# Attention on transposed scores, with the reciprocal of a whole bank of broadcast sums on VectorE

**Profile.** One profiled execution on the slowest core, in us unless ns is written; L12 is line 12 of the kernel. 1 busy time (PEld: TensorE's weight loads), 2 busy tenths in 40 slices (PEclk: granted clock), 3 DMA queues, 4 the chain that ended last, 5 costly groups with the idle time before them and its releaser, 6 DMA issues. The chain is left out here.

```text
span 3008.8 us, 43231 instructions
## 1 busy us (share of the span) xinstructions
PE 2943.3 (98%) x14720; PEld 2419.5 (80%) x14720; DVE 1606.8 (53%) x2886; ACT 1290.0 (43%) x2924; POOL 787.5 (26%) x394
## 2 busy tenths in 40 slices
PE   7999998999998999999999999999999999999999
PEld 6888887888887788888888888888888888887777
DVE  5300334410233767667667667667667667666552
ACT  3211222211123657556556557556556556555210
POOL 4112555310552403203203203203203202200411
PEclk9999999999999999999999999999999999999999
DMA  5222444321443301101001101101101101100311
GB/s 192 74 81 74 134 135 145 116 80 46 126 140 97 113 18 50 36 15 51 32 18 51 32 18 47 36 18 44 39 18 43 40 18 43 40 8 1 114 61 49
DMA packets 160424, 187.79 MB, mean 62 GB/s; under 512 B 7616, under 2 KB 114112, under 8 KB 160192
## 3 DMA queue, kind: packets, MB, share of 16 engines
q1 hardware_dynamic: 72080, 134.49, 13.8%
q10 hardware_dynamic: 88112, 50.34, 5.6%
HBM read 138.68 MB, written 46.14 MB: 61 GB/s over the span
## 5 line engine op out<-in xcount | busy, mean ns | idle before, releaser
L906 ACT ACTIVATE pt_hi<-ps_p 128x512 fp32r<-128x512 f32 x768 | 460.1, 599 | 708.8 <-PE ps_p L805 705.9
L960 DVE TENSOR_TENSOR pt_lo<-ps_p,pt_hi 128x512 fp32r<-128x512 f32 x768 | 529.8, 690 | 364.3 <-ACT pt_hi L906 363.3
L951 DVE TENSOR_REDUCE mx<-ps_s 128x1 f32<-128x512 f32 x768 | 524.0, 683 | 19.4 <-PE ps_s L52 14.4
L885 ACT ACTIVATE pr<-ps_s,nm 128x512 f32<-128x512 f32 x768 | 524.3, 683 | 19.8 <-issue 12.9
L50 PE MATMUL ps_u<-w_hi,kv_hi 128*128 128x512 f32 x1280 | 510.8, 399 | 21.3 <-DVE kv_lo L428 13.0
L52 PE MATMUL ps_u<-w_hi,kv_lo 128*128 128x512 f32 x1280 | 501.0, 391 | 0.0
L51 PE MATMUL ps_u<-w_lo,kv_hi 128*128 128x512 f32 x1280 | 500.2, 391 | 0.0
L805 PEld LDWEIGHTS ps_p<-ident,pr 128*128 128x128 f32 x3072 | 382.3, 140 | 105.2 <-issue 0.6
L805 PE MATMUL ps_p<-ident,pr 128*128 128x128 f32 x3072 | 461.0, 272 | 0.0
L435 DVE TENSOR_REDUCE ss<-sq 128x4 f32<-128x512 f32 x112 | 77.0, 687 | 599.5 <-ACT sq L346 599.5
L50 PE MATMUL ps_s<-kq 128*128 128x512 f32 x768 | 356.5, 464 | 19.5 <-POOL kq L738 10.9
(11 more groups left out here) (143 smaller groups left out, 4114.8 us busy)
## 6 DMA issues: line engine op xcount, KB each, us to landing
stage_a<-in_w_kvq SPq DMA_DIRECT2D x48, 1024.0 KB, 5.5
q_s<-ev ACTq DMA_DIRECT2D x64, 256.0 KB, 2.3
stage_b<-q_s SPq DMA_DIRECT2D x64, 256.0 KB, 2.6
stage_b<-in_wo SPq DMA_DIRECT2D x32, 512.0 KB, 3.5
k_s<-ev ACTq DMA_DIRECT2D x48, 256.0 KB, 2.3
v_s<-vev ACTq DMA_DIRECT2D x48, 256.0 KB, 2.3
stage_b<-k_s SPq DMA_DIRECT2D x16, 768.0 KB, 4.4
stage_b<-v_s SPq DMA_DIRECT2D x16, 768.0 KB, 4.2
```

What stands on the lines that cost most here:

```text
L885: nc.scalar.activation(pr[:, n % 2, i, c * CW:(c + 1) * CW], ps_s[:, y % RB, :], ACT.Exp, bias=nm[:, n % 2, i:i + 1], accum_out=rs[:, n % ...
L906: nc.scalar.activation(pt_hi[:, j % 2, :], ps_p[:, j % 2, :], ACT.Copy).then_inc(s_phi, 1)
L951: nc.vector.reduce_max(mx[:, n % 2, i, c:c + 1], ps_s[:, s % RB, :], AX.X).then_inc(s_max, 1)
L960: nc.vector.tensor_tensor(pt_lo[:, j % 2, :], ps_p[:, j % 2, :], pt_hi[:, j % 2, :].bitcast(F32), ALU.subtract).then_inc(s_plo, 1)
```

**Timings so far.**

| what | before |
|---|---|
| median of 3 runs | 3004.56 us (3004.04 to 3011.23) |
| span of the profiled execution | 3008.8 us |
| TensorE matmul busy | 2943.3 us, 98% |
| VectorE busy | 1606.8 us, 53% |
| ScalarE busy | 1290.0 us, 43% |
| GpSimd busy | 787.5 us, 26% |

**Computes.**

```python
def attention(latents, context, Wq, Wk, Wv, Wo, q_norm_w, k_norm_w):   # 32 heads, 8 KV heads, head size 128
    kv = concatenate([context, latents], axis=1)                       # 1536 keys
    q, k, v = latents @ Wq, kv @ Wk, kv @ Wv                           # split into heads
    q, k = rms_norm(q, q_norm_w), rms_norm(k, k_norm_w)
    probs = softmax(einsum('bhgqd,bhkd->bhgqk', qg, k) / sqrt(128))    # 4 query heads share a KV head
    return einsum('bhgqk,bhkd->bhgqd', probs, v).reshape(...) @ Wo

x = x + attention(layernorm(x), ctx, ...)
x = x + experts(layernorm(x), A, B, Wr)     # top 16 of 64 experts of rank 16
```

**Change tried.** The attention now computes scores transposed, keys on the partitions, so the exponentials are already in the form that the product with the values wants, and no probabilities are transposed. The row maximum is taken from an extra high-high product in the old orientation. Its negative, on a diagonal, is multiplied by ones into the score bank ahead of the first four key tiles; tiles 4 to 11 add the difference to the tile four before (the projections now store key differences), so a bank is accumulated three times over. ScalarE takes each exponential twice, once in full precision and once rounded; GpSimd subtracts them for the low part. VectorE sums the exponentials over key tiles in three block sums, each of four tiles; two matmuls with ones sum over the partitions and broadcast, and VectorE takes the reciprocal of that 128x512 bank in two halves. GpSimd multiplies the output by it. The projections store keys, queries and values already split, and the attention loads them without a split. The core of the diff, shortened:

```diff
@@ projections: keys as differences, outputs stored as high and low @@
+                        if t >= LAG_D:
+                            dve.wait_ge(s_kn, b * NORMS + NORMS + u + 1)
+                            nc.vector.tensor_tensor(kn[:, (u - LAG_D) % RING, :], kn[:, u % RING, :],
+                                                    kn[:, (u - LAG_D) % RING, :], ALU.subtract).then_inc(s_delta, 1)
...
+            def store(o, done, dst_hi, dst_lo, view):
+                act.wait_ge(s_ehi, done)
+                act.dma_start(dst_hi, e_hi[:, o % 2, :].bitcast(F32).rearrange(view, h=HPC)).then_inc(s_st[o % 2], 16)
+                act.wait_ge(s_elo, OUTS + done)
+                act.dma_start(dst_lo, e_lo[:, o % 2, :].bitcast(F32).rearrange(view, h=HPC)).then_inc(s_st[o % 2], 16)
...
@@ attention, one step s of 96 in the body, 12 to a head @@
+    LAG_M = 12
+    LAG_S = LAG_M + 15
+    LAG_V = LAG_S + 3
+    LAG_SUM = LAG_S + 16
+    LAG_RI = LAG_S + 16
...
+                raw = ((b + 1) * GRP - 1) * KT + LAG_WO + u
+                WO_SLOTS[raw % BODY] = (raw // BODY, b, u)
...
@@ GpSimd @@
+                        nc.gpsimd.tensor_tensor(pt_lo[:, y % 3, :], pr[:, y // BLK % 2, 1 + y % BLK, :],
+                                                pt_hi[:, y % 4, :].bitcast(F32), ALU.subtract).then_inc(s_plo, 1)
...
+                        nc.gpsimd.tensor_tensor(on[:, :], oraw, rb[:, :], ALU.mult).then_inc(s_on, 1)
...
@@ TensorE @@
+                        pe.wait_ge(s_rslo, heads(k, n))
+                        pe.wait_ge(s_ri, heads(k, n - 1))
+                        pe.wait_ge(s_add, units(k, pieces_before(s)))
+                        nc.tensor.matmul(ps_m[:, :], ones[:, :], rs_hi[:, :], start=True, stop=False)
+                        nc.tensor.matmul(ps_m[:, :], ones[:, :], rs_lo[:, :], start=False, stop=True).then_inc(s_sum, 1)
...
+                        pe.wait_ge(s_exp, tiles(k, y - SB))
+                        if j == 0:
+                            pe.wait_ge(s_diag, heads(k, n))
+                        if j < SB:
+                            nc.tensor.matmul(bank, ones[:, :], diag[:, :, :].rearrange("p i q -> p (i q)"),
+                                             start=True, stop=False, skip_group_check=True)
...
+                        pe.wait_ge(s_max, tiles(k, y - 2))
+                        nc.tensor.matmul(ps_x[:, i % 2, :], q_hi[:, r, i * P:(i + 1) * P],
+                                         k_hi[:, b, c * CW:(c + 1) * CW], start=c == 0, stop=True,
+                                         skip_group_check=True).then_inc(s_mx, 1)
...
-                        for i in range(QT):
-                            last = nc.tensor.transpose(ps_p[:, j % 2, i * P:(i + 1) * P],
-                                                       pr[:, n % 2, i, j * P:(j + 1) * P], ident[:, :])
-                        last.then_inc(s_tr, 1)
...
@@ ScalarE @@
+                        nc.scalar.activation(pr[:, y // BLK % 2, 1 + y % BLK, :], ps_s[:, j % SB, :], ACT.Exp)
+                        act.wait_ge(s_pv, tiles(k, y - 4))
+                        nc.scalar.activation(pt_hi[:, y % 4, :], ps_s[:, j % SB, :], ACT.Exp).then_inc(s_exp, 1)
...
@@ VectorE @@
+                        dst = rsum[:, :] if nth == 2 else pr[:, 1 - here, 0, :]
+                        terms = pr[:, here, (0 if nth else 1):, :].rearrange("p n q -> p q n")
+                        nc.vector.tensor_reduce(dst, terms, AX.X, ALU.add).then_inc(s_blk, 1)
...
+                        nc.vector.tensor_tensor(rs_lo[:, :], rsum[:, :], rs_hi[:, :].bitcast(F32), ALU.subtract)\
+                            .then_inc(s_rslo, 1)
...
+                        dve.wait_ge(s_sum, heads(k, n))
+                        dve.wait_ge(s_on, heads(k, n - 1))
+                        nc.vector.reciprocal(rb[:, 0:SQ // 2], ps_m[:, 0:SQ // 2])
...
+                        nc.vector.tensor_tensor(o_lo[:, h, :], on[:, :], o_hi[:, h, :].bitcast(F32), ALU.subtract)\
+                            .then_inc(s_olo, 1)
...
+                        nc.vector.reduce_max(mx[:, n % 2, i, c:c + 1], ps_x[:, i % 2, :], AX.X).then_inc(s_max, 1)
...
+                        nc.vector.reciprocal(rb[:, SQ // 2:], ps_m[:, SQ // 2:]).then_inc(s_ri, 1)
```

More of the change, by code:

```diff
@@ L65, in projections @@
     NORMS = NKV * KT + NQC * QT
-    VUNITS = NKV * KT
+    OUTS = UNITS
     ITEMS = CP + WP * (2 * NKV + NQC)
     K_UNITS = NKV * KT
+    V_UNITS = NKV * KT
+    LAG_D = CW // P
+    RING = 6
+    DELTAS = NKV * (KT - LAG_D)
     NORM_AT = {0: 0, 1: 1, 3: 2, 4: 3}
@@ L138, in projections, with out_of_norm, source, deltas_before @@
         SHARED = 3
+        def out_of_norm(m):
+            return m if m < K_UNITS else m + V_UNITS
+        def source(m):
+            if m >= K_UNITS:
+                return (m - K_UNITS) % 2
+            return (m - LAG_D) % RING if m % KT >= LAG_D else m % RING
+        def deltas_before(m):
+            return m // KT * (KT - LAG_D) + max(0, m % KT - LAG_D + 1)
+        def tokens(t):
+            if t < SC // P:
+                return kvc_hi, kvc_lo, slice(t * P, (t + 1) * P)
+            return kvx_hi, kvx_lo, slice((t - SC // P) * P, (t - SC // P + 1) * P)
         def halves(piece):
@@ L181, in _ @@
                                  w_view[:, p * WROWS:(p + 1) * WROWS, bass.ds(j * (2 * CW) + (2 * NKV + c) * CW, CW)])
+            sp.wait_ge(s_unit, NB * UNITS + K_UNITS + V_UNITS)
             for h in range(2):
[L185 to L188, removed]
+                sp.wait_ge(s_st[h], 16 * OUTS + 32)
+            loads.key(sp, 0, 0)
+            for n in range(GRP):
+                loads.query(sp, 0, n)
+            loads.value(sp, 0, 0)
         @block.gpsimd
@@ L250, in product @@
             def product(u, wbuf, t, rest_ready=None):
-                cols = slice(t * P, (t + 1) * P)
+                hi, lo, cols = tokens(t)
                 for j in range(DC):
@@ L301, in _ @@
                         m = u - 1
-                        transposes(m, b * NORMS + NORMS + m + 1, b * NORMS + NORMS + m - 1)
+                        if m % KT >= LAG_D:
+                            pe.wait_ge(s_delta, b * DELTAS + deltas_before(m))
+                        else:
+                            pe.wait_ge(s_kn, b * NORMS + NORMS + m + 1)
+                        transposes(m, b * OUTS + OUTS + m - 1)
                 def q_pass(j):
@@ L318, in q_pass @@
                             if r >= 1 or not isinstance(j, int):
-                                transposes(m - 1, b * NORMS + j * (2 * QT) + (NORMS + m),
-                                           b * NORMS + j * (2 * QT) + (NORMS + m - 2))
+                                pe.wait_ge(s_kn, b * NORMS + j * (2 * QT) + (NORMS + m))
+                                if isinstance(j, int) and r < 3:
+                                    free = out_of_norm(m - 3) + 1
+                                else:
+                                    free = K_UNITS + V_UNITS + r - 2
+                                transposes(m - 1, b * OUTS + j * (2 * QT) + (OUTS + free))
                 q_pass(0)
@@ L568, in spread_vector, with __init__, sem, key @@
                                          self.y_hi[:, rows, cols].bitcast(F32), ALU.subtract).then_inc(self.s_xlo, 1)
-def attention(nc, stores, k_s, v_s, q_s, wo, x, wr_t, acc, ident, stage, s_stage, kq, norm, s_wr):
-    BLK = QT * (SK // CW)
+class Loads:
+    def __init__(self, nc, ctx, arena_a, arena_b, kd_s, v_s, q_s):
+        def sem(name):
+            return ctx.enter_context(nc.semaphore(name))
+        n_kd = NB * SK
+        self.k_hi = arena_a[:, 0:n_kd].rearrange("p (b t) -> p b t", b=NB)
+        self.k_lo = arena_a[:, n_kd:2 * n_kd].rearrange("p (b t) -> p b t", b=NB)
+        self.q_hi = arena_a[:, 2 * n_kd:].rearrange("p (n t) -> p n t", n=GRP)
+        self.v_hi = arena_b[:, 0:n_kd].rearrange("p (b t d) -> p b t d", b=NB, t=KT)
+        self.v_lo = arena_b[:, n_kd:2 * n_kd].rearrange("p (b t d) -> p b t d", b=NB, t=KT)
+        self.q_lo = arena_b[:, 2 * n_kd:].rearrange("p (n t) -> p n t", n=GRP)
+        self.kd_s, self.v_s, self.q_s = kd_s, v_s, q_s
+        self.s_k = [sem("l_k0"), sem("l_k1")]
+        self.s_v = [sem("l_v0"), sem("l_v1")]
+        self.s_q = [sem(f"l_q{n}") for n in range(GRP)]
+    def key(self, eng, g, b):
+        for dst, src in zip((self.k_hi, self.k_lo), self.kd_s):
+            eng.dma_start(dst[:, b, :].bitcast(F32), src[bass.ds(g, 1), b, :, :].rearrange("o d t -> d (o t)"))\
+                .then_inc(self.s_k[b], 16)
+    def value(self, eng, g, b):
+        for dst, src in zip((self.v_hi, self.v_lo), self.v_s):
+            eng.dma_start(dst[:, b, :, :].rearrange("p t d -> p (t d)").bitcast(F32),
+                          src[bass.ds(g, 1), b, :, :, :].rearrange("o p t d -> p (o t d)")).then_inc(self.s_v[b], 16)
+    def query(self, eng, g, n):
+        for dst, src in zip((self.q_hi, self.q_lo), self.q_s):
```

(212 more changed lines are left out.)

581 lines of the change are left out of this document (252 added, 329 removed).

**Forecast.** TensorE bounded the attention before; VectorE would decide whether its saving of about 90 us could be had. About 100 us of stall and 20 us of fill, drain and small waits cancel it: 3,030 us, range 2,935 to 3,090.

**After the run.** Change in run time: +16.5%.

The kernel became slower: 3504.97 us (median of 4 runs, 3496.46 to 3507.41) against 3004.53 us (4 runs), a ratio of 1.165 with an interval of 1.1629 to 1.167.

| stage | before, us | after, us | difference |
|---|---|---|---|
| projections | 961.6 | 995.2 | +33.6 |
| attention | 1833.8 | 2299.5 | +465.7 |
| experts | 213.4 | 210.9 | -2.5 |

A forecast was written before the change was run, and what follows sets the result against it.

The forecast's parts named there:

- the saving on TensorE: Attention matmuls: without transposes a head takes 26.4 us, not about 28; about 90 us saved if TensorE stayed the limit.
- about 7.9 us, scaled from the same 512-element reduction: VectorE, per head: three block sums over 2048 to 2560 elements, priced from the maximum's 512-element reduction, 683 ns.
- the forecast's 22: VectorE's total per head, in us or more, against 20.9 us of matmuls where no output projection runs.
- forecast at about 2.5 us a bank from two tiny instructions: VectorE's reciprocal: 128x1 to 128x4 adds 14 ns, 4.7 ns an element, so roughly 2.5 us a bank in two halves.
- The forecast's rival of eight passes: VectorE's reciprocal iterates eight times: about 4 us a bank, 3 us of stall a head, near 3,080 us; chance 0.3.
- About 2 us of TensorE stall in the three heads of four outside the output projection: Attention: TensorE waits about 2 us in those heads because of VectorE's load, about 100 us in all.
- the heads with the output projection cost no stall: Attention: the forecast placed its TensorE stall only outside the output projection, and named none for the fourth head.
- fill, drain and small waits: Remaining losses besides the stall, put at 20 us more.
- The forecast's other side: VectorE's reciprocal runs at the reduction's rate, 0.7 us; the stall mostly vanishes and the kernel takes 2,940 us.

**Why the forecast was right in its direction and wrong in its size.**

- **Main cause.** Outside the output projections VectorE, not TensorE, sets the pace of the new attention: between two of them it was busy 90.7 of 94.9 us. It needs per head 8.1 us for twelve maxima, 13.4 for three block sums, 3.5 for the reciprocal and about 3.6 for the rest, 28.6 us, while TensorE's 90 matmuls outside the output projection take 20.9 us. With the block sums read in order and the reciprocal replaced by a copy the kernel took 3123.2 us in place of 3504.97: 382 of the 500 us lost.
- **That the saving on TensorE is real but small, and that VectorE decides whether it can be had: right.** An undisturbed step fell from 1.84 to 1.62 us. VectorE was named as the engine that would eat the saving, and it did. The forecast was 3,030 us, up to 3,090; measured 3504.97.
- **The step that failed: "three block sums" at "about 7.9 us, scaled from the same 512-element reduction".** They take 13.4 us. This is 5.5 of the 6.6 us by which a head's work on VectorE exceeds the forecast's 22. The reduction that served as the scale reads its row in order; the block sums take one element out of every 2048 bytes. With the same number of elements read in order they took 2.27 and 2.81 us, 7.9 us a head just as scaled, and the kernel 3260.72 us, 244 us less. The pattern stood in the diff ("p n q -> p q n") and was not priced. The Trainium skill, SBUF — State Buffer (Door 1: The DMA port swizzle, the note on cachelines), says that full bandwidth needs consecutive accesses to the same 16-byte line and that each access which crosses to a new line pays. The trace agrees in direction, with 1.87 ns an element against 1.1; no run tried a shorter step.
- **The reciprocal, forecast at about 2.5 us a bank from two tiny instructions: right in kind, too low, and near by luck.** It takes 3.5 us. The forecast divided a difference of 14 ns between two small reciprocals; another 128x4 reciprocal in the same trace averaged 167 ns, and with that one the difference is 3 ns and the bank would have come out under 1 us. A copy in its place gave 3386.89 us, 118 us less. The Trainium skill, VectorE: DVE Perf Modes (the 8-slice pipeline), gives the reciprocal a repeat count of 8. The 6.8 ns an element measured here are 6.2 times the 1.1 ns of a block sum read in order, so the trace agrees that it costs several passes, but not that it costs eight. The forecast's rival of eight passes had about 4 us a bank and 3,080 us: the bank came out between the two prices, and the time far above both.
- **"About 2 us of TensorE stall in the three heads of four outside the output projection": the right place, far too small.** TensorE waited 257.2 us for maxima, all of it outside the output projections, which is 5.4 us for each of 48 heads. The size follows from the load: with the block sums read in order, and the reciprocal left as it is, these waits fell to 56.0 us.
- **That the heads with the output projection cost no stall: wrong.** There TensorE waited 98.5 us, up to 6.7 us at a time, because the first unit wants the bank that the reciprocal still reads. Starting it two steps later removed that wait and 59 us (3445.89 us), while the waits for maxima rose from 257.2 to 280.4 us: as long as VectorE has too much to do, part of a wait removed in one place comes back in another.
- **What the forecast did not have at all: the clock.** Where TensorE idled 6.4 us, the granted clock fell to 0.51 of full, the 1.2 GHz level, and matmuls followed at 0.43 us in place of 0.23. Over the attention the clock was 0.93, against 0.99 before, and about 500 matmuls ran at the slower pace, which by that difference is an estimate of 100 us.
- **Even with the block sums as cheap as forecast, 3,030 us would not have come.** The kernel whose sums take 7.9 us still took 3260.72 us, and with a copy in place of the reciprocal as well, 0.8 us a bank and not 2.5, 3123.2 us. In the first of the two TensorE waited 71.8 us in the output projection for the reciprocal and 80.9 us at a head's first product with the values, most of it for ScalarE's copy of the only output bank. The forecast had only 20 us for "fill, drain and small waits".
- **The forecast's other side, 2,940 us with a fast reciprocal, did not come with its conditions met.** A copy for the reciprocal, 0.8 us a bank, with block sums at 7.9 us is that side, and gave the 3123.2 us. With GpSimd's output product also four steps earlier and the output projection two steps later it took 3061.45 us. The profiled execution is 52 us over that of the kernel before; 31 of them lie in the projections and 21 in the attention, where TensorE still waits 29.9 us for ScalarE's copy and 29.5 us for maxima. In the projections TensorE's transposes of the keys wait 23.4 us for VectorE's keys and their differences, against 4.4 us before; no run took those apart, so that part is argued from the trace alone.

**What to carry to other kernels.**

Price an instruction by its access pattern as well as its element count: the same reduction cost 1.7 times as much with a step of 2048 bytes between its terms. When work leaves the busiest engine, add up the whole new load of the engine that receives it, per unit of work, against the new pace; here 28.6 us against 20.9 was most of the loss, and waits for single banks were part of the rest. And look at the granted clock behind a long idle stretch of TensorE: here 6.4 us of idle cost about 2.8 us more in the matmuls behind it.

**What the runs showed of the hardware.**

- A reduction on VectorE of float32 in SBUF to 128x512 takes 2.27 us for 2048 elements in order and 3.84 us with a step of 2048 bytes; the 2560-element one 2.81 and 4.79.
- A reciprocal of 128x256 from PSUM takes 1.74 us where a copy takes 0.41; on 128x4 it took 0.17, so the small one says little about the rate.
- A subtraction on VectorE with both operands in SBUF swings with what GpSimd does beside it: the output's low part took from 0.68 to 1.79 us, 1.68 on average after the change and 0.95 with GpSimd's product four steps earlier, while the rest of the sum went the other way, from 0.74 to 1.45 us. The Trainium skill, SBUF — State Buffer (Who interferes with whom), states that a VectorE instruction with two SBUF inputs contends with a GpSimd instruction that reads SBUF, and that a reduction on trn2 doesn't; both agree with these rows, as the last block sum of a head kept within 4.60 and 4.86 us throughout.
